# Attention with the keys' pass 28 units behind the queries' pass instead of 24

### Which function is being tuned?

```python
x = L0_attn_x                                   # 8 x 512 x 128
x = x + 0.5 * _L0_ffn_ref(_layernorm(x), ...)
x = x + _L0_attn_ref(_layernorm(x), ...)
x = x + 0.5 * _L0_ffn_ref(_layernorm(x), ...)

def _L0_attn_ref(...):
    ...
    scores = jnp.einsum('blhd,bshd->bhls', q, k) / math.sqrt(D_HEAD)
    weights = jax.nn.softmax(scores, axis=-1)
    out = jnp.einsum('bhls,bshd->blhd', weights, v).reshape(B, L, D_MODEL)
    return out @ W_o.T

def _L0_ffn_ref(...):
    ...
    attn = jax.nn.softmax(scores, axis=-1)
    ctx = jnp.einsum('bhqk,bkhd->bqhd', attn, v).reshape(b, s, d)
    x = x + ctx @ Wo + bo
    ...     # second layernorm, gate over 8 experts, expert and residual MLP
```

### What was edited?

The keys' pass starts 28 units behind the queries' pass in place of 24. Everything that is placed by keys' units (exponentials, products with the values, moves of the outputs) moves with it; what is placed by queries' units (maxima, their turning, the reciprocal at unit 4) stays.

```diff
@@ attend
     MAXES = HEADS * TPB
     HM = MAXES // 2
     HQ = SEQ // 2
-    LAG = 24
+    LAG = 28
     PV_LAG = 3
     BLOCKS = 2 * KT * GROUPS
     O_STEP = BLOCKS // GROUPS
```

### What did one profiled run look like?

The page is one execution under the profiler, slowest core; times in us unless marked ns, Lnnn a source line. Parts: engine busy times, 40 slices in busy tenths (PEclk is TensorE's granted clock), DMA queues, the critical chain, the costliest instruction groups (busy, mean ns, idle before and its releaser), DMA issues. The chain is left out here.

```text
span 1925.4 us, 31795 instructions
## 1 busy us (share of the span) xinstructions
PE 1470.6 (76%) x11904; PEld 617.3 (32%) x11904; DVE 1320.9 (69%) x1900; ACT 1116.2 (58%) x1538; POOL 418.4 (22%) x473
## 2 busy tenths in 40 slices
PE   2478888888588948388888887347888888858894
PEld 2212222222557944112222222221222222255794
DVE  6898888883572237888888882789888888356222
ACT  6347777778233424267777776534777777823342
POOL 3500000000165535300000000250000000016554
PEclk9868998989589978688899899577899988958997
DMA  7512222211012732412122211051222221001275
GB/s 203 200 65 59 62 62 62 61 46 22 16 54 92 219 114 79 159 50 60 60 60 61 59 42 33 7 201 62 61 62 60 62 60 46 21 18 52 90 214 166
DMA packets 105995, 153.20 MB, mean 80 GB/s; under 512 B 27099, under 2 KB 75115, under 8 KB 104994
## 3 DMA queue, kind: packets, MB, share of 16 engines
q1 hardware_dynamic: 100866, 142.91, 24.7%
q0 software_dynamic: 4992, 8.45, 1.3%
HBM read 99.78 MB, written 52.15 MB: 79 GB/s over the span
## 5 line engine op out<-in xcount | busy, mean ns | idle before, releaser
L942 DVE TENSOR_REDUCE maxes<-f_att_ring 128x2 f32<-128x1024 f32 x512 | 606.8, 1220 | 85.7 <-PE f_att_ring L848 76.8
L990 ACT ACTIVATE f_att_probs<-f_att_ring 128x1024 f32<-128x1024 f32 x512 | 515.9, 1027 | 177.7 <-PE f_att_ring L873 170.5
L894 PE MATMUL f_att_ps_o<-f_att_probs,v 128*9 128x256 f32 x4096 | 334.9, 401 | 3.5 <-ACT f_att_probs L990 3.4
L942 DVE TENSOR_REDUCE maxes<-a_att_ring 128x2 f32<-128x1024 f32 x256 | 303.6, 1220 | 44.9 <-PE a_att_ring L848 40.3
L990 ACT ACTIVATE a_att_probs<-a_att_ring 128x1024 f32<-128x1024 f32 x256 | 258.1, 1026 | 90.5 <-PE a_att_ring L873 86.8
L873 PE MATMUL f_att_ring<-q_stack,k_stack 51*128 51x512 bf16 x1024 | 211.9, 410 | 78.8 <-DMA q_stack<-f_att_m_part 55.7
L848 PE MATMUL f_att_ring<-k_stack,q_stack 48*128 48x512 bf16 x1024 | 219.6, 426 | 65.4 <-PEq L1487 28.6
L894 PE MATMUL a_att_ps_o<-a_att_probs,v 128*9 128x256 f32 x2048 | 168.1, 403 | 1.6 <-ACT a_att_probs L990 1.6
L873 PEld LDWEIGHTS f_att_ring<-q_stack,k_stack 51*128 51x128 bf16 x1024 | 49.7, 94 | 311.0 <-DVE maxes L942 134.3
L1297 ACT ACTIVATE f_moe_hidden<-f_moe_psh,f_moe_weights 128x256 f32<-128x256 f32 x184 | 76.8, 470 | 122.0 <-PE f_moe_psh L1244 118.7
L873 PE MATMUL a_att_ring<-q_stack,k_stack 51*128 51x512 bf16 x512 | 105.9, 410 | 41.3 <-DMA q_stack<-a_att_m_part 31.0
(11 more groups left out here) (180 smaller groups left out, 1696.0 us busy)
## 6 DMA issues: line engine op xcount, KB each, us to landing
f_moe_weights<-in_mlp SPq DMA_DIRECT2D x46, 578.0 KB, 4.4
q_stack<-q_dram SPq DMA_DIRECT2D x96, 96.0 KB
k_stack<-k_dram SPq DMA_DIRECT2D x96, 96.0 KB
v<-v_dram SPq DMA_DIRECT2D x24, 288.0 KB, 3.0
q_dram<-f_proj_part SPq DMA_DIRECT2D x16, 384.0 KB, 2.8
k_dram<-f_proj_part SPq DMA_DIRECT2D x16, 384.0 KB, 2.6
q_stack<-q_dram SPq DMA_DIRECT2D x96, 64.0 KB
k_stack<-k_dram SPq DMA_DIRECT2D x96, 64.0 KB
```

What stands on the lines that cost most here:

```text
L894: last = pe.matmul(ps_o[32 * g:32 * g + VW, j % 2, q], v_sb[b % 2][:, kt, 4 * j + g, :], probs[:, (8 * j + 2 * kt + g // 2) % PROBS, g % 2 ...
L942: dve.tensor_reduce(by_pair[:, half, :, c], ring_slot("queries", r * UNITS + w), AX.X, ALU.max).then_inc(q_maxed, 1)
L990: act.activation(probs[:, v % PROBS], ring_slot("keys", b * UNITS + v), ACT.Exp, scale=SCALE).then_inc(exp_done, 1)
```

### How fast was the old version?

| | before |
|---|---|
| median of 3 runs | 1931.08 us (1926.67 to 1932.68) |
| profiled execution, own time / span | 1927.6 us / 1925.4 us |
| mean granted TensorE clock | 0.859 |
| PE busy | 1470.6 us (76%) |
| DVE (VectorE) busy | 1320.9 us (69%) |
| ACT (ScalarE) busy | 1116.2 us (58%) |
| POOL (GpSimd) busy | 418.4 us (22%) |
| row maxima, L942 (two feed-forward calls / attention call) | 606.8 us x512 / 303.6 us x256 |
| exponentials, L990 (the same) | 515.9 us x512 / 258.1 us x256 |

### Faster or slower?

Run time went up by 1.3%.

| | before | after |
|---|---|---|
| median | 1929.68 us (4 runs) | 1953.85 us (4 runs, 1953.37 to 1957.09) |
| span of the profiled execution | 1925.4 us | 1951.5 us |
| mean granted TensorE clock | 0.859 | 0.860 |
| DVE busy | 1320.9 us | 1318.4 us |
| ratio of the times | | 1.0129, 95% interval 1.0108 to 1.0149 |

What follows compares the result with a forecast made beforehand. VectorE's row maxima were taken to set the pace, about 1.21 us a unit, plus two stalls a round. Rounds +23 us and ends -3 us gave +20 us, so 1951 us, range 1933 to 1968.

Steps and rivals of the forecast that it cites:

- The fixed chain: SyncE, stack loads' release to reciprocal: all 20.2 us slide by 4.8 us, so the wait at unit 4 grows to about 7.4 us.
- The wait that vanishes: Keys' scores waiting at unit 8 for the second half of the maxima: need moves to unit 12, -3.3 us a round.
- the stretch of slow matmuls behind a stall: TensorE's slow matmuls following a stall in a round: expected to stay, so no gain was counted.
- Net of a round: Settled attention rounds: longer denominators' wait less vanished maxima wait, +1.5 us each; five rounds in three attentions, +23 us.
- The ends: Attention ends: four added keys-only units, about 4.5 us an attention, roughly cancelled by vanishing maxima waits; -3 us over all.
- The other side: Output stores land sooner, chain slides only two units, a round gains about 0.9 us, 1916 us; faster by over 0.3%: 0.15.

### Why was the prediction right, and where its terms were off?

Terms used here: a pass over one sequence is a round of 32 units, at 1.21 us a unit. The queries' pass takes the row maxima, and the keys' pass, LAG units behind, uses them. VectorE inverts the denominators (the reciprocal) at unit 4 of the queries' round. The release is the moment at which enough keys' units are done for SyncE to issue the second half of the next stack loads, and the stores and the denominators' loads follow them in its order. A settled round is one of the five between the first and the sixth reciprocal of an attention, 15 in all.

**The main cause.** The kernel with the keys' pass 28 units behind is slower because VectorE waits longer in each round for the denominators' loads: 153.7 us over the span instead of 47.7 us. Its wait for scores fell at the same time, from 117.1 to 33.9 us, so 22.8 us are left, nearly the 24.2 us by which the kernel became slower. The same change of the distance without any change of the lag, the reciprocal moved from unit 4 to unit 0, gives 1952.7 us against 1928.1 us of the kernel before; the change itself gave 1953.9 us against 1929.7 us. The lag of 28 with the reciprocal moved along to unit 8 gives 1934.8 us against 1928.1 us. So the cost is for the most part in the distance between the keys' units and the reciprocal. The lag has a smaller cost of its own at equal distance: 6.7 us with the reciprocal at unit 8 against lag 24 with unit 4, and 8.4 us with unit 6 (1920.0 us) against lag 24 with unit 2 (1911.6 us). The third such pair, unit 4 against lag 24 with unit 0, shows none, but there the kernel with lag 24 also waits longer for scores, 52.0 us against 33.9. The 24.2 us can't be split cleanly into the two.

**The fixed chain, right.** The prediction said that 20.2 us from the stack loads' release to the reciprocal would slide by four units, 4.8 us, and that the wait at unit 4 would grow to 7.4 us. After the change the chain took 20.2 us in the round shown, with 7.08 us of wait. The mean over 18 rounds is 19.78 us both before and after. The wait grew by (153.7 - 47.7) / 21 = 5.0 us over the 21 reciprocals, and in the settled rounds from 1.7 to 6.9 us, 5.2 us. It is a chain of issue and landing: 7.35 us of SyncE issuing twelve stack loads, the stores issued at 264.59 and only 8.9 us later, when they had landed, the denominators' loads. The Trainium skill, "DMA: Bandwidth & Descriptors", section "Two DMAs through the same engine are not ordered", says that a DMA that reads what an earlier one wrote must wait for that one's completion semaphore before it is issued; the kernel does so, and this case's trace shows the price, 8.9 us between the two issues. What part of it is owed to the stack loads still under way was not isolated by a run, but the trace bears on it. In the last round of an attention no stack loads stand ahead of the stores, and there it took 5.7 us in the kernel before:

```profile
444.88 2.48 SPq L762 DMA_DIRECT2D o_dram<-f_att_o_sb  x4
450.54 2.71 SPq L770 DMA_DIRECT2D f_att_den<-o_dram  x4
```

The other 18 rounds have a mean of 8.2 us. That last round has no queries' pass either, so not all of the 2.5 us need come from the loads.

**The wait that vanishes, right in kind and too small.** The prediction counted -3.3 us a round for the maxima's transfers, which are no longer late. VectorE's wait for scores fell by 83.2 us, 4.0 us for each of the 21 rounds that have a reciprocal. In a settled round it fell from 5.9 to 1.6 us: the one long stop, 3.25 us on the mean, is gone, as predicted, and the shorter gaps fell from 2.6 to 1.6 us, which the prediction had at nothing. It said that the stretch of slow matmuls behind a stall would stay. Before, TensorE stopped twice in the round shown, and three units behind the second stop ran at the lower clock; after, it stops once, and it is two units. In the first attention it was 4, 2, 3, 4, 2 and 3 units behind the six stops before, and two behind each of the six after. That the shorter gaps fell because of it is read from the timelines, not tried. The matmuls of PE before the change, around the stop:

```profile
273.79 0.39 PE L873 MATMUL f_att_ring<-q_stack,k_stack 51*128 51x512 bf16 x2 [2.14 <-DVE maxes L942]
...
278.17 0.61 PE L873 MATMUL f_att_ring<-q_stack,k_stack 51*128 51x512 bf16 x2 [3.22 <-DMA q_stack<-f_att_m_part]
...
280.10 0.61 PE L873 MATMUL f_att_ring<-q_stack,k_stack 51*128 51x512 bf16 x2
...
282.04 0.61 PE L873 MATMUL f_att_ring<-q_stack,k_stack 51*128 51x512 bf16 x2
...
283.70 0.39 PE L873 MATMUL f_att_ring<-q_stack,k_stack 51*128 51x512 bf16 x2
```

and after it:

```profile
279.10 0.61 PE L873 MATMUL f_att_ring<-q_stack,k_stack 51*128 51x512 bf16 x2 [7.14 <-DVE maxes L942]
...
281.04 0.61 PE L873 MATMUL f_att_ring<-q_stack,k_stack 51*128 51x512 bf16 x2
...
282.73 0.39 PE L873 MATMUL f_att_ring<-q_stack,k_stack 51*128 51x512 bf16 x2
```

A pair of score matmuls takes 0.61 us there and 0.39 us otherwise, and the granted clock is 0.50 from 278 to 283 us before the change, the lower of the two levels, 1.2 GHz; after the change it is 0.57 from 279 to 283 us and 1.00 from 283 to 290 us. The Trainium skill, "TensorE: Matmul & The Clock Gate", section "Part 1: The HAM clock gate (the "warmup" mystery)", calls the half rate the default that activity releases; the trace agrees, with 0.61 us behind a gap of 7.14 us and 0.39 us two units later. The length of a gap alone does not tell: behind one of 2.14 us the first pair took 0.39 us, behind one of 2.05 us (at 413.06 us of the same trace) 0.61 us, and behind one of 4.31 us (lag 24, reciprocal at unit 2, at 226.56 us) 0.39 us.

**Net of a round.** Predicted +1.5 us; measured 47.93 - 46.80 = +1.1 us, so 17 us over 15 rounds instead of 23. VectorE's waits account for 5.2 - 4.3 = +0.9 us of it.

**The ends, missed.** The prediction counted -3 us for all three attentions, since vanished waits would cancel the four added keys-only units, put at 4.5 us an attention, for which it names no row. The spans differ by 26.1 us, so the ends cost 26.1 - 16.9 = 9.2 us. Two thirds of that, 6.1 us, lie ahead of the first reciprocal of each attention (2.8, 0.8 and 2.4 us, the second and third counted from the end of the attention before, with the work between the attentions in it): the same chain reaches it, 178.80 us before and 181.62 us after in the first attention, with 2.59 us of wait grown to 7.47 us. In this stretch the maxima aren't issued behind any denominators, and less wait could vanish: between 100 and 131 us VectorE waited 3.0 us for scores before and 0.7 us after, where a settled round had 4.3 us to give. The prediction had charged the longer wait to the five rounds behind the first reciprocal alone. Behind the sixth reciprocal, where the added units lie, the three attentions together lost only 3.7 us. The two errors, 6 us too much in the rounds and 12 us too little at the ends, have opposite signs, and so the sum is 6 us short where one of its terms is 12 us off. The start from 1931.1 us, where the median of the kernel before is now 1929.7 us, hid another 1.4 us. That 1951 us came so near to the measured 1953.9 us is in part luck.

**The other side.** That the output stores would land sooner and let the chain slide by two units only did not happen: stores to denominators' issue was 267.99 - 259.25 = 8.7 us before and 273.49 - 264.59 = 8.9 us after in the rounds shown, and 8.2 and 8.4 us on the mean of the 18 rounds with stack loads ahead. The loads are still issued directly ahead of the stores, so the stores had nothing less to queue behind. (The price named for this side, 1916 us, is near its own terms: 15 x 0.9 = 13.5 us off 1931 gives 1917.6, with the -3 us of the ends 1914.6.)

**What the prediction did not see.** The time isn't a straight line of the lag. A lag of 26 took 1910.7 us, 17 us less than 24 and 43 us less than 28. A round is the stretch from the reciprocal to the next release plus the fixed chain of about 20 us. The stretch is 298.93 - 272.10 = 26.8 us at lag 24, 296.36 - 270.59 = 25.8 us at 26 and 305.21 - 277.41 = 27.8 us at 28. The release at lag 24:

```profile
298.93 0.76 SPq L666 DMA_DIRECT2D q_stack<-q_dram  x1
```

The stretch holds 19, 21 and 23 units, and at 1.21 us a unit that is an estimate of 23.0, 25.4 and 27.8 us. At lag 28 it is all VectorE's pace, at 26 nearly so, and at 24 stops of 3.8 us come on top. Each two units of lag add 2.4 us, and the first two also take the stop of TensorE out. With the lag left at 24, the reciprocal at unit 2 gave nearly the same, 1911.6 us, and the lag of 28 with unit 6 gave 1920.0 us. Why one wait of VectorE is cheaper than two stops, one of them TensorE's, I read from the timelines: behind its own wait VectorE finds full ring slots and takes three units without a gap, while behind TensorE's wait it starts 1.1 us after the matmuls (278.17 to 279.24 us) and then has gaps of 0.71 us. Such gaps come behind its own wait too, but they add up to less: in a settled round VectorE waits 1.7 + 5.9 = 7.6 us before, and 4.6 + 2.1 = 6.7 us at lag 26. That reading was not isolated by a run of its own.

### What carries over to other kernels?

When a constant shifts one pass against another, list what is placed by which pass: every chain that starts at one and ends at the other gets shorter or longer by the shift, and its slack has to be read before the shift is made. Here the deadline belonged to a small operation, a reciprocal of 0.55 us placed in the in-order stream of the engine that sets the pace, and moving that deadline two units earlier gained 16 us, while four units earlier lost 25 us and four later changed nothing. Two stalls of a round that hang in one issue order are not two costs: removing the first, by the reciprocal at unit 8, only made the second longer, 5.6 us in place of 3.3, with no gain in time (1929.0 against 1928.1 us).

### What did the runs show of the hardware?

Small stores that are issued behind a burst of twelve loads took 8.2 us before the change and 8.4 us after it (means of 18, from 7.1 to 9.1) from the first issue until the next dependent transfer could be issued, though the issuing itself takes 2.2 us. In the last round of each attention, with no loads ahead of them, they took 5.6 to 5.7 us.

In the rounds shown, TensorE ran three units at the lower clock behind a gap of 3.22 us and two behind one of 7.14 us (0.61 us for a pair of matmuls instead of 0.39), and the first pair behind a gap of 2.14 us still took 0.39 us. Elsewhere the first pair took 0.61 us behind a gap of 2.05 us and 0.39 us behind one of 4.31 us.
